# The order of store and gather on GpSimd in a mixture-of-experts stage

### Which function is being tuned?

```python
T, H, E, CAP, K = 1024, 512, 64, 128, 6
topk_w, topk_idx = top_k(softmax(xf @ gate_w.T), K)
# buf_tok[e, c]: the token in place c of expert e (T where the place is empty)
gx = concat(xf, zeros(1, H))[buf_tok]                 # E x CAP x H
g, u = split(einsum('ech,ehi->eci', gx, gate_up_proj))
eo = einsum('eci,eih->ech', silu(g) * u, down_proj) * buf_w[..., None]
routed = zeros(T + 1, H).at[buf_tok].add(eo)[:T]
out = x + routed + shared_expert(xf)
```

### What was edited?

In GpSimd's loop over the experts the store of expert e is issued ahead of the gather of expert e+4. Both keep their waits, tiles and queues.

```diff
             for e in range(E - 1):
+                add(e)
                 if e + G < E:
                     gather(e + G)
-                add(e)
```

### What did one profiled run look like?

The page is one execution under the profiler, slowest core; times in us unless marked ns, Lnnn a source line. Parts: engine busy times, 40 slices in busy tenths (PEclk is TensorE's granted clock), DMA queues, the critical chain, the costliest instruction groups (busy, mean ns, idle before and its releaser), DMA issues.

```text
span 895.3 us, 15429 instructions
## 1 busy us (share of the span) xinstructions
PE 822.9 (92%) x6176; PEld 579.0 (65%) x6176; DVE 391.9 (44%) x877; ACT 249.5 (28%) x462; POOL 256.6 (29%) x221
## 2 busy tenths in 40 slices
PE   5899999999999999999999988999999999888992
PEld 4676676766766676756545566767776777666760
DVE  2466473737556473743477521322222222222224
ACT  2236253434526252352202021111111211111210
POOL 2211111121201112100034133454444444444430
PEclk9999999999999999999999998999999999999997
DMA  9660000000000000300016097999999999999848
GB/s 340 240 236 14 12 2 1 13 1 14 1 13 1 12 2 1 97 29 12 1 37 234 25 363 240 298 315 315 279 278 304 298 311 273 303 294 315 233 79 273
DMA packets 33526, 136.78 MB, mean 153 GB/s; under 512 B 5172, under 2 KB 6708, under 8 KB 29376
## 3 DMA queue, kind: packets, MB, share of 16 engines
q1 hardware_dynamic: 19280, 106.94, 32.5%
q0 software_dynamic: 14192, 29.08, 15.7%
HBM read 114.53 MB, written 25.69 MB: 157 GB/s over the span
## 4 chain that ended last, share of the span: by engine, by line
PE 55%; DMA 28%; issue 8%; DVE 3%; POOL 3%; ACT 2%; SPq 0%; POOLq 0%; DVEq 0%; ACTq 0%
DMA sums<-arena 24%; PE job_bank L932 8%; PE job_bank L1010 6%; PE job_bank L967 5%; PE job_bank L1015 4%; PE job_bank L908 3%; PE job_bank L903 3%; PE job_bank L1034 3%; DMA arena<-x3n_rows,arena 3%; PE job_bank L913 2%; PE job_bank L975 2%; PE s_all L1059 2%; PE job_bank L926 2%; PE job_bank L938 2%; PE s_all L1104 2%
## 5 line engine op out<-in xcount | busy, mean ns | idle before, releaser
L1104 PE MATMUL s_all<-arena 128*128 128x128 f32 x1536 | 188.7, 281 | 0.4 <-ACT arena L596 0.4
L1104 PEld LDWEIGHTS s_all<-arena 128*128 128x128 f32 x1536 | 183.5, 198 | 1.1 <-issue 1.1
L495 POOL DMA_INDIRECT sums<-arena x63 | 99.9, 1586 | 168.1 <-DVE arena L827 138.8
L457 POOL TENSOR_TENSOR arena<-arena,rden 128x512 f32<-128x512 f32 (+1 forms) x40 | 38.3, 958 | 323.7 <-DVE rden L681 323.7
L817 DVE TENSOR_TENSOR arena<-arena,s_all 64x256 f32<-64x256 f32 x64 | 22.8, 356 | 218.7 <-ACT arena L606 218.7
L526 ACT COPY arena<-job_bank 128x512 f32<-128x512 f32 (+3 forms) x146 | 71.0, 503 | 87.1 <-PE job_bank L903 28.2
L596 ACT COPY arena<-job_bank 128x512 f32<-128x512 f32 x64 | 37.4, 586 | 173.1 <-PE job_bank L1091 173.1
L486 POOL DMA_INDIRECT arena<-x3n_rows,arena x64 | 67.3, 1052 | 43.7 <-issue 36.0
L1091 PEld LDWEIGHTS job_bank<-cst,arena 128*128 128x128 f32 x256 | 29.7, 142 | 72.6 <-DMA arena<-x3n_rows,arena 44.3
L635 DVE COPY arena<-job_bank 128x384 f32<-128x384 f32 (+4 forms) x120 | 67.8, 569 | 18.7 <-PE job_bank L1015 10.0
L606 ACT ACTIVATE arena<-s_all 64x384 f32<-64x384 f32 x64 | 31.0, 484 | 143.0 <-PE s_all L1104 143.0
(11 more groups left out here) (126 smaller groups left out, 1067.6 us busy)
## 6 DMA issues: line engine op xcount, KB each, us to landing
arena<-experts_w SPq DMA_DIRECT2D x32, 2304.0 KB, 10.4
arena<-mw SPq DMA_DIRECT2D x5, 960.0 KB, 15.8
arena<-woT SPq DMA_DIRECT2D x1, 2560.0 KB, 11.4
sums<-arena SPq DMA_DIRECT2D x10, 256.0 KB, 10.0
x3n_rows<-arena SPq DMA_DIRECT2D x9, 256.0 KB, 2.0
sums<-x_all SPq DMA_DIRECT2D x2, 1024.0 KB, 11.2
arena<-sums SPq DMA_DIRECT2D x2, 1024.0 KB, 6.7
x_all<-sums SPq DMA_DIRECT2D x8, 256.0 KB, 6.7
```

Of the source, the lines that this page charges most:

```text
L495: nc.gpsimd.indirect_dma_start(sums[e % 2], bass.IndirectOffsetOnAxis(row_of[:, e:e + 1], 0), eo[:, e % G], None, compute_op=ALU.add).then ...
L1104: last = mm(gu_bank[r % 2][:, m * P:(m + 1) * P], w[:, k, m], gxT[:, r % 2, k * P:(k + 1) * P], start=k == 0, stop=k == KD - 1)
```

### How long did it take before?

| what | value |
|---|---|
| time, median of 3 (lowest, highest) | 900.88 us (894.76, 903.06) |
| the profiled execution: time, span | 897.13 us, 895.3 us |
| TensorE busy | 822.9 us, 92% |
| GpSimd busy | 256.6 us, 29% |
| gathers, L486 | 64, 1052 ns of GpSimd each |
| accumulating stores, L495 | 63, 1586 ns of GpSimd each |
| first and last turn, L1091 | start at 516.71 and 858.73 us |
| DMA engines busy, 560 to 840 us | 96% or more of each 40 us |

### What did the forecast say?

The prediction took the loop of turn, store, gather and landing to bound the expert stage; 60 turns x (7.75 - 5.43) = 139 us on top of 900.9 gave 1040 us, range 985 to 1095.

### Faster or slower?

The edit cost 21.5% of the run time.

The changed kernel takes 1094.59 us (median of 4 runs, 1089.92 to 1099.09) against 901.97 us before: 1.2148 times as long, with a 95% interval of 1.2098 to 1.2197. The direction was forecast, the size was not: 139 us were expected and 192.6 were added. The profiled execution took 1089.92 us with a span of 1087.8 us, 192.5 us more than the span before.

What follows compares the result with a forecast made beforehand.

Steps and rivals of the forecast that it cites:

- The mechanism: Expert stage: the swap moves each gather one pair later, so it feeds the turn two places on, not three.
- What bounded the kernel before: Expert stage: a loop from turn to gather to landing, (8.18 + 7.8) / 3 = 5.33 us an expert.
- The pace: Expert stage after the change: 7.75 us an expert taken, against 5.43 before, for sixty turns.
- The clock: TensorE in the expert stage: granted clock fell to 0.66 after a gap; a gap of some 3 us every expert.
- between 6.1 and 7.99: Expert stage pace in us: 6.1 with landings at the fastest, 4.0 us; 7.99 with the median landing, 7.8 us.
- The landings: Gathers in the expert stage: 7.8 us at the median, should shorten as a slower pace leaves DMA engines no longer full.
- The strongest way to end not slower: Expert stage: landings fall below 4 us once DMA is uncrowded; at 2.7 us, 901 us; within 1% had chance 0.03.

### Why the prediction had the direction and not the size

**The mechanism was right.** The prediction said that swapping store and gather only moves each gather one expert later, so that its round trip must fit into two turns of TensorE instead of three. That is the main cause of the measured 192.6 us: with the store still ahead of the gather, but the gather reaching five experts on instead of four (eight tiles instead of four), the kernel took 897.19 us, 0.999 times the time before. That is the DMA order of the kernel before again, so it is the pairing of store and gather that costs, not the tiles. The turns' idle time, 30.8 us before and 174.4 us after the change, was 30.9 us there.

**What bounded the kernel before was right too.** The prediction took the round trip (8.18 us from turn to gather, 7.8 us to the landing) over three turns, 5.33 us an expert. With the gather six experts on, the kernel took 868 to 888 us in four runs, each less than every run before, so that loop was the limit; the next one, the stores' landings, stood close behind it.

**The pace was mis-sized.** The prediction put 7.75 us an expert after the change; it was 8.60 over the whole stage, and 8.89 over the 52 experts in its middle that ran in pairs. It let a shorter landing outweigh the clock; the clock's part was far larger and the landing hardly shortened:

- The clock. The prediction named the drop but gave it no term of its own. It expected a gap of some 3 us at every expert; the experts came in pairs with one gap of 6 us. In the pair read closely the granted clock was 0.50 towards the end of the gap and 0.68 in the 4 us behind it. Over the 26 pairs the way from turn to gather took 10.07 us instead of 8.18. That is 0.95 us an expert, and it is the term that was missing. With ten idle matmuls behind every down product the clock stayed up, that way took 8.16 us, and the kernel took 1034.77 us, 55 to 60 us less, with more work on TensorE. Its pace, 7.68 us, is nearly the predicted one: with the clock up, the loop ran as the prediction had it. That it comes so close is in part luck, as 7.75 was chosen between 6.1 and 7.99 and not worked out. The landings waited for were shorter there as well, 7.26 us on average instead of 7.65, so not the whole difference is the clock's; why they were is not shown. The Trainium skill, "TensorE: Matmul & The Clock Gate", part 1, says that "the default state is throttled, and activity releases the throttle"; the trace agrees: over the expert stage from 560 us on the mean granted clock was 0.82 in the changed kernel and 1.00 with the ten idle matmuls.
- The landings. The prediction let the landing on the path shorten to 7.3 us, as 7.75 x 2 - 8.18 says, because the DMA engines were no longer full. The median did fall, from 7.8 to 5.2 us. But the two experts of a pair meet the weight stream differently: one gather started 2.9 us after a 2304 KB load in the pair read closely, and takes 6.9 to 8.2 us over all pairs; the other comes when the load is nearly through and takes 4.2 to 5.2. TensorE waits for the slow one, so the path from gather to turn got 7.71 us: 0.2 us an expert. With the weight loads cut to 64 numbers a row all gathers landed within 5.9 us and the kernel took 974.65 us. The Trainium skill, "DMA: Bandwidth & Descriptors", under "Queues, rings and completion order", says that each DMA engine takes turns between the queues that have work for it; the traces agree as far as they go, since the late gathers are those that share the engines with a load; that they alternate no trace here shows.

The two terms, 0.95 and 0.2, make up the 1.14 us between 7.75 and 8.89. Over 52 experts that is 59 us; the total was missed by less, 53.6 us, as the first and last experts were quicker.

**The strongest way to end not slower did not come about.** It asked for landings under 2.7 us once the DMA engines were less crowded; with hardly any weight traffic the shortest was 3.7 us, and the kernel was still slower than before.

### What carries over to other kernels?

Where an in-order engine issues a store and a prefetch in one loop, swapping them changes the distance of the prefetch, even when the number of buffers stays. Count from which event the prefetch is issued to the use it feeds: round trip over that number of steps gives the pace, and one step less of three costs half the pace again. For the landing take that of the transfer that is waited for, not the median, and where a wait opens a gap on TensorE, take the work behind it at the clock that the trace shows after such gaps.

### What had not been expected of the hardware

- Useless work made a kernel faster: 153.2 us of idle matmuls took 55 to 60 us off the time, as TensorE's gate and up matmuls ran 277 ns each instead of 316.
- In the middle of the stage the gathers of the changed kernel fell into two kinds by the phase of the weight stream, 4.2 to 5.2 us and 6.9 to 8.2 us, though every expert does the same.
- The chain that ended last put 24% of the span on the stores' landings before and after the change; moving the gather alone removed the loss, so that share was not what set the pace of the changed kernel.
